# A graph-attention edge loop: GpSimd copies the source columns of two sets of edges at once

### Which function is being tuned?

```python
proj = (x @ Wp.T).reshape(-1, H, FO)
scores_src = jnp.sum(proj * a_src, axis=-1)
scores_trg = jnp.sum(proj * a_trg, axis=-1)
s = scores_src[src] + scores_trg[trg]
s = jax.nn.leaky_relu(s, negative_slope=0.2)
s = s - jnp.max(s)
exp_s = jnp.exp(s)
denom = jax.ops.segment_sum(exp_s, trg, num_segments=N)
attn = exp_s / (denom[trg] + 1e-16)
weighted = proj[src] * attn[:, :, None]
out = jax.ops.segment_sum(weighted, trg, num_segments=N)
```

### What does the change do?

GpSimd has one index tile for each pair of sets of a round (four tiles of eight columns) in place of one for each set of a round's half (four tiles of four columns). The first pair's columns are copied at the start of the round, and those of each next pair behind the gathers of the even set of the pair ahead, without a wait on the weighing. Gathers of even sets wait for their pair's copy; gathers of odd sets wait for the freed row buffer alone.

```diff
-        idx, rows = tiles("idx", [P, SET], I32), tiles("rows", [P, SET, ROW])
+        idx, rows = tiles("idx", [P, 2 * SET], I32, n=ROUND // 2), tiles("rows", [P, SET, ROW])
...
                 at = counts(pool, c, 2)
+                one_more = value_of(pool, c + 1)
+
+                def sources(pair):
+                    nc.gpsimd.tensor_copy(idx[pair][:], m["src_tab"][:, bass.ds(ROUND * SET * it + pair * 2 * SET, 2 * SET)]
+                                          ).then_inc(idx_ready[pair], 1)
+
+                sources(0)
                 for u in range(ROUND):
-                    k = u % BUF
+                    k, pair = u % BUF, u // 2
                     pool.wait_ge(begun, 1)
-                    pool.wait_ge(weigh_done[k], at(u))
-                    nc.gpsimd.tensor_copy(idx[k][:], m["src_tab"][:, bass.ds(ROUND * SET * it + u * SET, SET)]
-                                          ).then_inc(idx_ready[k], 1)
-                    pool.wait_ge(begun, 1)
-                    pool.wait_ge(idx_ready[k], at(u))
+                    if u % 2 == 0:
+                        pool.wait_ge(idx_ready[pair], one_more)
                     pool.wait_ge(weigh_done[k], at(u))
                     for i in range(SET):
+                        col = u % 2 * SET + i
                         nc.gpsimd.indirect_dma_start(
                             rows[k][:, i, :], None, table,
-                            bass.IndirectOffsetOnAxis(ap=idx[k][:, i:i + 1], axis=0)).then_inc(gathered[k], 16)
+                            bass.IndirectOffsetOnAxis(ap=idx[pair][:, col:col + 1], axis=0)).then_inc(gathered[k], 16)
+                    if u % 2 == 0 and u + 2 < ROUND:
+                        sources(pair + 1)
```

### What does the profiler show before the change?

The page is one execution under the profiler, slowest core; times in us unless marked ns, Lnnn a source line. Parts: engine busy times, 40 slices in busy tenths (PEclk is TensorE's granted clock), DMA queues, the critical chain, the costliest instruction groups (busy, mean ns, idle before and its releaser), DMA issues. The chain is left out here.

```text
span 3778.0 us, 49193 instructions
## 1 busy us (share of the span) xinstructions
PE 2184.1 (58%) x12497; PEld 1820.7 (48%) x12498; DVE 2042.7 (54%) x5824; ACT 864.6 (23%) x2320; POOL 1852.4 (49%) x2221
## 2 busy tenths in 40 slices
PE   3755555655555555555555555655014369999990
PEld 3444444444444444443444444444003369999990
DVE  6554545545455455554455545556765546666654
ACT  1221111111111111111111111111012135555540
POOL 1026666666666666666666666665006522222110
PEclk7977677766777667677667776767555579999995
DMA  1333333333333333333333333332222232222116
GB/s 54 113 97 92 87 91 91 89 88 90 87 87 88 89 87 90 89 89 89 92 86 91 90 90 87 89 91 71 76 65 66 77 109 68 75 81 67 45 45 207
DMA packets 163795, 326.42 MB, mean 86 GB/s; under 512 B 41638, under 2 KB 95893, under 8 KB 163779
## 3 DMA queue, kind: packets, MB, share of 16 engines
q0 software_dynamic: 98560, 256.53, 24.9%
q1 hardware_dynamic: 45678, 50.33, 4.5%
q10 hardware_dynamic: 19540, 19.40, 1.6%
HBM read 278.03 MB, written 47.99 MB: 86 GB/s over the span
## 5 line engine op out<-in xcount | busy, mean ns | idle before, releaser
L620 POOL DMA_INDIRECT rows<-proj_table,idx x1568 | 1496.8, 955 | 684.6 <-issue 643.2
L662 PE MATMUL banks<-weighed,onehot 128*128 128x264 f32 x3136 | 1182.6, 541 | 1052.3 <-DVE weighed L733 765.0
L662 PEld LDWEIGHTS banks<-weighed,onehot 128*128 128x128 f32 x3136 | 799.6, 268 | 1245.0 <-issue 1075.2
L717 DVE TENSOR_REDUCE target<-banks 128x32 f32<-128x96 f32 x393 | 100.6, 256 | 951.0 <-remote 889.7
L733 DVE TENSOR_TENSOR weighed<-rows,banks 128x1024 f32<-128x1024 f32 x392 | 474.4, 1210 | 0.0
L837 ACT ACTIVATE banks<-score,neg_bound 128x32 f32<-128x32 f32 x392 | 114.1, 291 | 1492.3 <-DVE score L726 1074.8
L1435 POOL DMA_INDIRECT results_by_token<-yrow,goes_to x104 | 110.8, 1065 | 478.9 <-DVE yrow L1383 349.7
L832 ACT CAST onehot_t<-banks 128x512 bf16<-128x512 f32 x395 | 228.0, 577 | 470.0 <-remote 445.4
L699 DVE TENSOR_TENSOR onehot<-banks,key_tab 128x512 f32<-128x512 f32 x397 | 270.8, 683 | 0.0
L1322 ACT ACTIVATE hid<-banks,params 128x256 f32<-128x256 f32 x416 | 198.0, 478 | 267.7 <-PE banks L1278 261.2
L1177 POOL DMA_INDIRECT tokens_by_expert<-r_xn,slot x100 | 118.6, 1186 | 273.8 <-issue 230.9
(11 more groups left out here) (240 smaller groups left out, 3127.6 us busy)
## 6 DMA issues: line engine op xcount, KB each, us to landing
rows<-proj_table,idx POOLq DMA_INDIRECT x1568
w_raw<-in_L_ffn_W_dram POOLq DMA_DIRECT2D x16, 1024.0 KB
xrow<-tokens_by_expert SPq DMA_DIRECT2D x106, 128.5 KB
c_y<-results_by_token SPq DMA_DIRECT2D x10, 1120.0 KB
proj_table<-trow ACTq DMA_DIRECT2D x50, 128.9 KB
xin<-in_x_dram SPq DMA_DIRECT2D x50, 125.0 KB
skip_rows<-srow ACTq DMA_DIRECT2D x50, 125.0 KB
r_skin<-skip_rows SPq DMA_DIRECT2D x25, 250.0 KB
```

The source lines that it names most:

```text
L620: nc.gpsimd.indirect_dma_start(rows[k][:, i, :], None, table, bass.IndirectOffsetOnAxis(ap=idx[k][:, i:i + 1], axis=0)).then_inc(gathered[ ...
L662: mm = nc.tensor.matmul(acc_bank[u // 2 % 2][:, 0:ROW], onehot[u][:, i, :], weighed[:, k * SET + i, :], start=(u % 2 == 0 and i == 0), sto ...
```

### How long did it take before?

| | |
|---|---|
| median time (range) | 3790.32 us (3778.05 to 3794.01) |
| profiled execution | 3779.64 us, span 3778.0 us |
| edge loop, from GpSimd's first index copy at 246 us | 2390 us, 392 sets |
| busy in it: PE, DVE, ACT, POOL | 1333, 1226, 423, 1574 us |
| granted TensorE clock in it | 0.71 |
| gathers L620 | 1568, 955 ns each |
| index copies L614 | 392, 196 ns each |

### What happened to the run time?

The kernel now needs 5.0% more time.

The changed kernel takes 3981.67 us (median of ten, 3958.86 to 3986.78) beside 3789.24 us for the kernel before (median of ten): 1.0498 times as long, 95% interval 1.0473 to 1.0523. The profiled execution has a span of 3979.3 us. The loss lies in the edge loop, which goes from the first index copy at 246 us to 2833 us, 2587 us in place of 2390; its granted TensorE clock is 0.71 in both.

What follows compares the result with a forecast made beforehand. The prediction took GpSimd's gathers and the consumer (TensorE with VectorE and ScalarE) to limit the edge loop in turns. It took 50 us off the loop, nothing elsewhere: 3790 - 50 = 3740 us, range 3685 to 3798 us.

Steps and rivals of the forecast that it cites:

- GpSimd loses 0.57 us a set, some 200 us in all.: GpSimd in the edge loop: a pair sheds some 1.1 us of copy and waits, some 200 us over 49 rounds.
- The consumer can take only what it waits for gathers, at most 158.4 us; 50 us come off.: VectorE's wait for gathered rows in the edge loop bounds the gain at 158.4 us; a third or half remains.
- At the low clock the consumer falls behind, and GpSimd is blocked then.: Edge loop: at clock 0.89 the consumer waits for gathers; at 0.67 it falls behind and GpSimd, four buffers ahead, is blocked.
- Part comes back as lower clock, since TensorE will be busier.: TensorE in the edge loop: busier where the clock is high, so lower clock returns part of the gain; no separate size.
- The strongest way to the other side: Edge loop: clock falls once TensorE works more, ending near 3800 us; chances 0.26 within 0.5%, 0.09 slower.

### Why was the prediction wrong?

The prediction was 3740 us, 3685 to 3798 us, and faster as the likeliest. Measured were 3981.67 us, 1.0498 (1.0473 to 1.0523) of the kernel before.

**The main cause.** When GpSimd issues gathers more closely, TensorE's semaphore increments, by which it tells the other engines that matmuls are done, reach them later. In the changed kernel they came 5.8 us behind their matmuls in the mean, 24% of them by over 10 us; before it was 4.8 us and 8.5%. VectorE and ScalarE stand still until an increment arrives, sets are weighed later, and GpSimd then waits for free row buffers: its wait for weighed sets went from 109.5 us to 644.5 us. With a pause put back ahead of each set (an unused copy that GpSimd waits for) and all else of the change left in place the kernel took 3738.79 us, 0.9919 of the kernel before. With one gather a set in place of four, none of TensorE's increments was over 0.015 us late and the loop of 2587 us took 1344 us. What it is in the gathers that delays them stays open (below).

**"GpSimd loses 0.57 us a set, some 200 us in all."** Right in kind and somewhat low: two unblocked sets need 10.1 us in place of 11.4, 0.67 us a set. A kernel that slows each gather a little, so that two sets need 11.2 us again, took 3791 us, 1.0063 of the kernel before: giving this gain back takes nearly all of the loss away.

**"The consumer can take only what it waits for gathers, at most 158.4 us; 50 us come off."** The wait fell by 46 us, from 158.4 to 112.8. That this is near 50 is luck. The forecast was that a third or a half of the wait, 53 to 79 us, remains and that some of the gain is lost to the clock; 112.8 us remained. Of the 158.4 us only 52.9 were put down to the landing of gathers, 105.5 to "issue", in which VectorE waited for nothing that the profile shows, and that part stayed (107.5 us), so there were hardly more than 53 us to take. What lay in another wait was not in the sum.

**"At the low clock the consumer falls behind, and GpSimd is blocked then."** This is the step that failed. The prediction took some 950 us of VectorE's waiting at the reduce, where it needs TensorE's target scores, for the work of a slow TensorE, a pace of its own that the gathers don't touch. That wait rose by 251 us to 1202 us while the matmuls and the mean clock (0.71) stayed the same. In the kernel with a quarter of the gathers it was 6.6 us. The wait belonged to the gathers all along. The trace of the kernel before held two signs of it: 889.7 of the 951.0 us were marked "remote", with no matmul as releaser, and VectorE's reduce began 5.8 us in the mean, at most 15.3 us, after the end of the matmuls that it needs.

**"Part comes back as lower clock, since TensorE will be busier."** Nothing moved: the mean clock of the loop was 0.71 before and after, and TensorE was busy for 49% of the loop in place of 56%, not for more. The direction was the wrong way round, too. In the kernel with one gather a set TensorE is busy 948 of 1344 us, the share highest of all, and its clock is 0.96. In the changed kernel it stands still from 1632.5 to 1635.9 us at a clock of 1.00, and has 0.50 in the stretch from 1639.3 to 1642.6 us. The clock fell behind idleness. That agrees with the Trainium skill, "TensorE: Matmul & The Clock Gate", section "HAM oscillation — how this bites in real kernels", where idle gaps between groups of matmuls are what lowers the clock again. The low clock of the loop is a consequence of the waits and adds to them (eight matmuls take 3.86 us in place of 2.02); it isn't their cause.

**The strongest way to the other side** was told as "each quicker stretch is paid with a longer one at 0.67, near 3800 us". It has the wrong mechanism, as the clock did not fall, and is 180 us short.

**Pace or pause.** It isn't a matter of the gathers having to land between two sets. With the pause spread over all gathers (0.41 us between them in place of 0.30, 0.53 us once in eight, and 1.4 us only once in 32) the kernel took 1.0063 of the time before, at 11.2 us for two sets. At the pace of before, 11.4 us, but with one longer pause in eight gathers it took 1.0141, against 1 with a pause in four. So of the 5.0% most goes with the mean pace. The 1.4% may be the unbroken run of eight, but TensorE's increments were no more often over 10 us late there than before (8.5% in both), so how it would cost them isn't shown.

**What stays open.** With all gathers but a quarter of the bytes of each the kernel took 3977.4 us, as the changed one, so it is something that each gather brings whatever its size: GpSimd's work for it, or the DMA engines' increments for it. The Trainium skill, "DMA: Bandwidth & Descriptors", section "Why a DMA increments its semaphore by 16 and not by 1", says that for a DMA issued from GpSimd each of the 16 engines raises the semaphore by one. That agrees with the program, where VectorE waits for 64 a set, and their number is the same in the changed kernel and in the one with a quarter of the bytes; that these increments hold TensorE's back was not tried. The trace shows only when the long delays end: of the increments over 10 us late in the changed kernel 92% come more than 1.5 us behind the end of the latest gather, when GpSimd is blocked (9% in the kernel before). Nor is it settled why the kernel with the pause put back is 0.8% quicker than the one before; its pace is a little slower still (11.5 us for two sets), which fits the trend but is no proof. And the delays are read from profiled executions; no run shows whether the recording itself has a part in them.

### What carries over to other kernels?

Before making an engine that issues indirect DMAs quicker, look whether the engines that wait for TensorE are released when its matmuls end. If such a wait is marked "remote" and ends microseconds after the matmul, its time may belong to the gathers, as here, and grow with their pace. Fewer gathers can then be worth far more than closer ones: with three of four gathers left out, and their rows with them, this kernel took 27% less than the kernel before. An upper bound by "what the consumer waits for gathers" holds only if the consumer's other waits don't depend on the gathers, and that has to be checked first.

### What did the runs show of the hardware?

- TensorE's increments were held back under a stream of gathers from GpSimd, by up to 20 us in the changed kernel, while in the same loop VectorE's came 0.012 us and ScalarE's 0.009 us after their instructions. The longest delays ended in bunches 0.06 to 0.09 us apart, one such bunch 2.4 us after the end of the last gather.
- The matmuls themselves weren't slowed: eight of the matmuls that sum the weighed rows take 2.02 us at full clock both in the changed kernel and with a quarter of the gathers. The Trainium skill, "SBUF — State Buffer", section "SBUF: two separate sides", says that DMAs and compute operations don't slow each other. For the matmuls' own durations the traces agree; the delay lies behind them, in the increments.
- A waited copy of GpSimd costs most of its time behind itself: 0.78 us stand ahead of the gather that follows the wait, 0.16 us if nothing is waited for. A second waited copy added 0.32 us.
